# Two-layer transformer sandwich on eight cores: leading passes ahead of the wait for the rest, and a residual folded into one instruction a tile

## The chip, the cores and the metric

The kernel runs on the eight cores of one Trainium2 chip. Every core runs the same program on its own data and none waits for another. The metric is the device time of the slowest core in microseconds (us), lower is better.

A core has five engines with a queue each: TensorE (PE; its weight loads are listed apart as PEld), VectorE (DVE), ScalarE (ACT), GpSimd (POOL) and SyncE (SP), which only starts DMAs here. The engines meet at semaphores: an instruction counts one up when it is done (`then_inc`), and a queue stops at `wait_ge` until the count is reached.

## What is computed

The reference applies four blocks to two batch rows of 1024 tokens with 128 features, each of the form x = x + norm(block(norm(x))):

```python
x = x + _layernorm(_L0_attn_ref(_layernorm(x), ...))   # 16 heads, softmax attention
x = x + _layernorm(_L0_ffn_ref(_layernorm(x), ...))    # sigmoid encoding, router, 8 experts (best 2), decoding
x = x + _layernorm(_L1_attn_ref(_layernorm(x), ...))   # linear attention: (q k^T) v without softmax
x = x + _layernorm(_L1_ffn_ref(_layernorm(x), ...))    # router, 8 experts of width 512 (best 2), gelu
```

The feed-forward part of the first layer begins with

```python
spikes_enc = sigmoid(inputs_embeds @ enc_W + enc_b)    # 128 -> 256
cont = flat @ s2c_W + s2c_b                            # 256 -> 64
```

and the last block's experts with `gelu(einsum('btd,edh->ebth', x, W1) + b1)`.

## The kernel before

A core takes one batch row whole (eight tiles of 128 tokens) up to the linear attention, and from there on its own quarter of it, 256 tokens in two tiles (`OWN_TILES`). The first attention takes the first 370 us or so. What follows it is in `behind_attention`, whose five inner functions `sync`, `tensor`, `scalar`, `vector` and `gpsimd` write each engine's instructions out in order; nothing is reordered by a planner. What a queue does next is thus the order of the lines, and all the rest is the semaphores.

**Products in three passes.** Where exactness matters, a product a @ b is made of rounded leading parts and what they leave: w_hi x_hi + w_hi x_lo + w_lo x_hi, three matmuls that add up in one bank. The leading part of the activations is a copy by ScalarE from the bank with the turned activations (`xT_hi`, line 1728; `x1T_hi`, line 1767). The rest is a subtraction by VectorE, which has to wait for the copy (`xT_lo`, line 1815; `x1T_lo`, line 1951). The leading part and the rest of the encoding weights are made by ScalarE and GpSimd (line 1356, semaphore `split`).

**Encoding.** The 1024 tokens go in two halves p = 0, 1 of 512. TensorE turns each half (`turn_x`, matmuls on line 1378), then `encode(p)` makes two output banks B and C with three passes each (lines 1400 to 1402) once `xT_lo` and `split` are there. ScalarE applies the sigmoid to each bank (line 1671), loading the sigmoid's table first, and TensorE's `condense` (line 1410) takes the sigmoids.

**Linear attention's end.** VectorE has the block's output in `post1`, takes its statistics (lines 1036 and 1039), waits for ScalarE's square root (line 1094), and makes reciprocal and `shift` (-mean times the reciprocal, lines 1101 and 1110, `factors`). `apply` (line 1117, an instruction a tile) writes the normalised tiles, and line 1946 adds them to x. Statistics, root, reciprocal, shift and apply follow again for the next norm, and TensorE turns the result (`turn_own`). `shift` is read by ScalarE in other norms, but not in those of the own tiles.

**Last layer.** `own_hidden(k)` makes chunk c = k mod 4 of expert e = k div 4 in three passes of 256 columns (lines 1565 to 1567), 32 chunks in all, ScalarE applies the gelu, and `own_out(k-2)` follows two chunks behind (line 1577). Between chunks 1 and 2 stands the router product `route_own` (line 1543), which reads the plain copy `x1T` (line 1953). VectorE makes the gates and adds the experts' weighted outputs.

**Keep-warm matmuls.** `keep_warm(nc, m, bank, n)` (line 92) puts n matmuls of 512 columns, whose result nobody reads, into TensorE's queue ahead of waits. Four of them stand between `turn_own` and the wait ahead of the last layer.

**Deferred shifts.** In the first two residual additions a tile's mean isn't subtracted: `add_residual` adds tile times reciprocal to x, an instruction a tile (line 1059), and `own_shifts` (line 1067) keeps the constant for the own tiles in `own_shift`. As a norm doesn't see a constant, it is added only in the last layer, at the fifth expert.

Of the kernel before, what the change touches and what calls it, by code (L numbers as in the profile page):

```python
# [19 lines left out]
ALU = mybir.AluOpType  # L20
# [4 lines left out]
P = 128  # L25
# [10 lines left out]
OWN = 256  # L36
OWN_TILES = OWN // P
# [17 lines left out]
HC = H1 // P  # L55
# [32 lines left out]
def keep_warm(nc, m, bank, matmuls):  # L88


    for _ in range(matmuls):
        nc.tensor.matmul(bank[:, 0:BANK], m.ident_bf[:, :], m.ident_bf[:, :].unsqueeze(1).broadcast_to([P, TILES, P]),  # L92
                         start=True, stop=True)
# [1082 lines left out]
def ffn_weights(m, sb):  # L1176
    w = m.ffn = Buffers()
    w.enc_raw, w.s2c = sb("enc_raw", [P, H0]), sb("s2c", [P, 2, M0])
    w.r1_raw, w.e1_raw = sb("r1_raw", [P, M0]), sb("e1_raw", [P, EXPERTS, P])
    w.r2, w.e2 = sb("r2", [M0, EXPERTS]), sb("e2", [P, EXPERTS, M0])  # L1180
    w.e2_b = sb("e2_b", [P, EXPERTS // 2])
    w.c2s, w.dec = sb("c2s", [P, H0]), sb("dec", [P, 2, P])
    w.enc_b, w.c2s_b = sb("enc_b", [P, 2]), sb("c2s_b", [P, 2])
    w.s2c_b, w.r1_b = sb("s2c_b", [M0, 1]), sb("r1_b", [M0, 1])
    w.e1_b, w.r2_b = sb("e1_b", [P, EXPERTS]), sb("r2_b", [P, EXPERTS])
    w.dec_b, w.ln_g, w.ln_b = sb("dec_b", [P, P]), sb("ln_g", [P, P]), sb("ln_b", [P, P])
    w.qkv_raw, w.wo = sb("qkv_raw", [P, 3, P]), sb("wo", [P, P])
    w.q_b, w.kv_rows = sb("q_b", [P, 1]), sb("kv_rows", [1, 2 * P])
    w.bo, w.wr = sb("bo", [P, P]), sb("wr", [P, EXPERTS])
    w.b1, w.b2 = sb("b1", [P, EXPERTS, HC]), sb("b2", [EXPERTS, P])  # L1190
    m.n = []
    for p in range(2):
        b = Buffers()
        b.stats, b.mv = sb(f"stats_half{p}", [P, TILES, 6]), sb(f"mv{p}", [P, TILES, 2])
        b.rstd, b.shift = sb(f"rstd_half{p}", [P, TILES]), sb(f"shift{p}", [P, TILES])
        b.scaled_var, b.square = sb(f"scaled_var{p}", [P, TILES]), sb(f"square{p}", [P, TILES])
        m.n.append(b)
    m.own_shift = sb("own_shift", [P, 2, OWN_TILES])

# [33 lines left out]
def behind_attention(nc, m, s):  # L1235


    with ExitStack() as ctx:
# [4 lines left out]
        R2 = range(2)  # L1243
# [34 lines left out]
        vk, mix = sb("vk", [P, P]), sb("mix", [P, P])  # L1278
# [21 lines left out]
        def list_of(a, tiles=TILES):  # L1300
            return [a[:, t, 0:P] for t in range(tiles)]
# [73 lines left out]
        def tensor(pe):  # L1375
# [17 lines left out]
                turn(A[p], xn[p], range(TILES)).then_inc(s["x_turned"], 1)  # L1393

            def encode(p):
                pe.wait_ge(s["xT_lo"], p + 1)
                pe.wait_ge(s["split"], 2)
                for j, out in enumerate((B[p], C[p])):
                    cols = slice(j * P, (j + 1) * P)
                    nc.tensor.matmul(out[:, :], enc_hi[:, cols], xT_hi[p][:, :], start=True, stop=False)  # L1400
                    nc.tensor.matmul(out[:, :], enc_hi[:, cols], xT_lo[p][:, :], start=False, stop=False)
                    nc.tensor.matmul(out[:, :], enc_lo[:, cols], xT_hi[p][:, :], start=False, stop=True
                                     ).then_inc(s["encoded"], 1)

            def condense(p):
# [150 lines left out]
                                            start=True, stop=True)  # L1556
                last.then_inc(s["bias1"], 1)

            def own_hidden(k):
                e, c = k // HC, k % HC  # L1560
                wait(pe, s["hidden1"], k - 3)
                if c == 0:
                    pe.wait_ge(s["w1_split"], e + 1)
                out, cols = HID1[c][:, 0:OWN], slice(c * P, (c + 1) * P)
                nc.tensor.matmul(out, w1_hi[:, e, cols], x1T_hi[:, :], start=True, stop=False)
                nc.tensor.matmul(out, w1_hi[:, e, cols], x1T_lo[:, :], start=False, stop=False)
                nc.tensor.matmul(out, w1_lo[:, e, cols], x1T_hi[:, :], start=False, stop=True
                                 ).then_inc(s["hidden1_sum"], 1)

            def own_out(k):  # L1570
# [73 lines left out]
            keep_warm(nc, m, C[0], 3)  # L1644
            turn_own()
            keep_warm(nc, m, C[0], 4)
            pe.wait_ge(s["x1T_lo"], 1)
            for k in range(STEPS1):
                own_hidden(k)
                if k == 1:  # L1650
                    route_own()
                if k == 9:
                    turn_own_gates()
                if k == 11:
                    own_bias()
                if k >= 2:
                    own_out(k - 2)
            for k in (STEPS1 - 2, STEPS1 - 1):
                own_out(k)

# [122 lines left out]
        def vector(dve):  # L1783
# [157 lines left out]
            dve.wait_ge(s["attended"], 1)  # L1941
            ch.link(nc.vector.tensor_tensor(post1[:, :, :], by_tile(A[0], OWN_TILES), over_tiles(w.bo, OWN_TILES), ALU.add))
            norms[0].stats(n[0], list_of(post1, OWN_TILES))
            norms[0].factors(n[0], OWN_TILES)
            ch.link(norms[0].apply(n[0], list_of(post1, OWN_TILES), list_of(xn1, OWN_TILES), range(OWN_TILES)))
            ch.link(nc.vector.tensor_tensor(own, own, xn1[:, :, :], ALU.add))
            norms[0].stats(n[0], list_of(own, OWN_TILES))
            norms[0].factors(n[0], OWN_TILES)
            norms[0].apply(n[0], list_of(own, OWN_TILES), list_of(xn1, OWN_TILES), range(OWN_TILES)).then_inc(s["xn1"], 1)
            dve.wait_ge(s["x1T_hi"], 1)  # L1950
            nc.vector.tensor_tensor(x1T_lo[:, :], A[1][:, 0:OWN], x1T_hi[:, :].bitcast(F32), ALU.subtract
# [10 lines left out]
            for e in range(EXPERTS):  # L1962
                gate = g1.gates[:, :, e:e + 1].broadcast_to([P, OWN_TILES, P])
                dve.wait_ge(s["eout1"], (e + 1) * HC)
                nc.vector.tensor_tensor(part1[:, :, :], by_tile(EOUT1[e % 2], OWN_TILES), gate, ALU.mult
                                        ).then_inc(s["part1"], 1)
                dve.wait_ge(s["part1"], e + 1)
                if e == 0:
                    dve.wait_ge(s["bias1"], 1)
                if e == EXPERTS // 2:  # L1970
                    for t in range(OWN_TILES):
                        nc.vector.tensor_scalar(own[:, t, :], own[:, t, :], own_shift[:, 0, t:t + 1],
                                                own_shift[:, 1, t:t + 1], ALU.add, ALU.add)
                old = by_tile(B[1], OWN_TILES) if e == 0 else mixed1[:, :, :]
                ch.link(nc.vector.tensor_tensor(mixed1[:, :, :], old, part1[:, :, :], ALU.add))
            norms[0].stats(n[0], list_of(mixed1, OWN_TILES))
            norms[0].factors(n[0], OWN_TILES)
            ch.link(norms[0].apply(n[0], list_of(mixed1, OWN_TILES), list_of(final, OWN_TILES), range(OWN_TILES)))
            nc.vector.tensor_tensor(own, own, final[:, :, :], ALU.add).then_inc(s["x_out"], 1)

# [20 lines left out]
w_hi_ready w_out_loaded w_split weighed wv_hi_ready wv_split y_added expert_out gate_rows gates_hi gates_lo hidden_sum outs select gated attended  # L2001
bias1 condensed cont_hi cont_lo dec_bias decode_sum decoded encoded eout1 ffn_dve gap gap1 gates gates1 gates1_T
gates1_turned gates_turned gk gk_made gram gram_sum hidden1 hidden1_sum logits logits1 mix mix_made mixed ones_behind
part1 residual q_sum qT routed router rows rows_made spikes spikes2 split spread stored tanh1 two_rows vk vk_made
w1_hi w1_split w2_loaded w_hi weights weights_T weights_turned wo_ordered x1T x1T_hi x1T_lo x1_turned x2_turned xT2
xT_hi xT_lo x_out x_turned xn1 xn_scalar xn_vector
""".split()
# [79 lines left out]
```

## Time and profile before

| what | value |
| --- | --- |
| median of 3 runs | 489.57 us (488.92 to 489.57) |
| the profiled execution: time | 490.3 us |
| its span on the slowest core, core 1 | 488.5 us |
| spans of the eight cores | 484.7 to 488.5 us |
| PE busy | 461.6 us (94%), 2701 matmuls |
| DVE, ACT, POOL busy | 286.1, 256.8, 314.9 us |

The page and the answers come from one execution, read on core 1. Times in rows are us from the start of the span. A busy TensorE isn't TensorE at its peak, as matmuls overlap and their ends are modelled; where matmuls follow one another, the distance between their starts is the cost. PEclk is the clock that the chip granted to TensorE, 1.00 for 2.4 GHz and 0.50 for 1.2 GHz. An instruction's idle time in brackets is what its engine waited ahead of it, with what ended the wait.

### The profile page before, as it was taken

The page shows a single profiled execution, that of the slowest core. Times are in us where ns is not written, and L with a number is a line of the kernel's source. Part 1 is how long each engine was busy: PE and PEld are TensorE (multiplying, and loading weights), DVE is VectorE, ACT ScalarE, POOL GpSimd, SP SyncE. Part 2 cuts the span into 40 slices and gives each one's busy share as a digit, 9 for nine tenths or more (in the row PEclk, how much of TensorE's full clock was granted, in tenths as well). Part 3 has the DMA queues.
Part 4 walks back from the last instruction along what each step waited for, and adds up shares of the span by engine and source line. Part 5 has one row for each costly group of instructions (what it writes and reads, how often), then busy time and mean ns, then how long its engine had stood idle before and what let it go on. Part 6 is the DMA issues. An engine that isn't in the chain of part 4 may idle for free.

```text
span 488.5 us, 7301 instructions; the slowest of 8 cores (484.7 to 488.5 us)
## 1 busy us (share of the span) xinstructions
PE 461.6 (94%) x2701; PEld 243.8 (50%) x2701; DVE 286.1 (59%) x548; ACT 256.8 (53%) x387; POOL 314.9 (64%) x182
## 2 busy tenths in 40 slices
PE   4989999999999999999999999999998899978995
PEld 2555445454445445454455545545454463534795
DVE  5765654656565655656656665655369436693433
ACT  4764655555555555556455554545534755412554
POOL 4447686786979699698977979888964826000000
PEclk9999999999999999999999999999999979999998
DMA  3200001111020200105011000100003900000000
GB/s 112 39 13 0 2 1 34 27 35 34 0 45 2 33 17 15 35 2 82 2 32 30 8 22 2 34 8 17 22 2 85 256 5 1 2 0 1 1 1 12
DMA packets 30935, 13.07 MB, mean 27 GB/s; under 512 B 17450, under 2 KB 27828, under 8 KB 30900
## 3 DMA queue, kind: packets, MB, share of 16 engines
q1 hardware_dynamic: 30900, 12.60, 11.7%
q8 instruction: 22, 0.36, 0.3%
q14 instruction: 13, 0.11, 0.1%
HBM read 12.34 MB, written 0.19 MB: 26 GB/s over the span
## 4 chain that ended last, share of the span: by engine, by line
PE 85%; DVE 8%; ACT 4%; DMA 1%; issue 1%; POOL 1%; SPq 0%; DVEq 0%; POOLq 0%
PE pv L412 24%; PE scores L391 18%; PE mx L345 10%; PE misc L447 3%; PE misc L323 3%; DVE stats_half L1036 2%; PE misc L422 2%; PE misc L325 2%; PE misc L324 2%; PE A_half L1577 1%; PE scores L397 1%; PE B_half L1577 1%; PE B_half L1453 1%; PE misc L318 1%; PE misc L364 1%; DMA b_qk<-in_L_attn_b_qkv_dram 1%
## 5 line engine op out<-in xcount | busy, mean ns | idle before, releaser
L1026 POOL TENSOR_TENSOR key_sum<-key_sum,probs 128x1024 f32<-128x1024 f32 (+1 forms) x96 | 222.6, 2319 | 22.7 <-ACT probs L642 11.8
L791 DVE TENSOR_REDUCE maxima<-mx 128x2 f32<-128x1024 f32 x120 | 147.0, 1225 | 116.4 <-PE mx L345 116.3
L642 ACT ACTIVATE probs<-scores 128x1024 f32<-128x1024 f32 x128 | 124.4, 1023 | 65.8 <-PE scores L391 50.4
L412 PE MATMUL pv<-probs,v 128*64 128x512 f32 x512 | 123.8, 605 | 0.0
L345 PE MATMUL mx<-ka,q_hi 64*128 64x512 f32 x248 | 63.4, 508 | 0.0
L412 PEld LDWEIGHTS pv<-probs,v 128*64 128x64 f32 x512 | 31.1, 136 | 54.5 <-issue 47.1
L391 PE MATMUL scores<-q_hi,kd_hi 64*128 64x512 f32 x256 | 54.0, 417 | 0.0
L391 PE MATMUL scores<-q_lo,kd_hi 64*128 64x512 f32 x256 | 50.5, 390 | 0.0
L391 PE MATMUL scores<-q_hi,kd_lo 64*128 64x512 f32 x256 | 50.5, 389 | 0.0
L345 PEld LDWEIGHTS mx<-ka,q_hi 64*128 64x128 f32 x248 | 23.4, 185 | 43.3 <-issue 22.5
L1026 POOL TENSOR_TENSOR key_sum<-probs 128x1024 f32<-128x1024 f32 (+1 forms) x16 | 36.9, 2307 | 5.4 <-ACT probs L642 5.4
L1010 POOL TENSOR_TENSOR heads_out<-raw,inv_sum 128x512 f32<-128x512 f32 x14 | 17.9, 1278 | 34.5 <-DMA inv_sum<-inv_sums 34.5
L391 PEld LDWEIGHTS scores<-q_hi,kd_lo 64*128 64x128 f32 x256 | 24.2, 184 | 5.4
L391 PEld LDWEIGHTS scores<-q_lo,kd_hi 64*128 64x128 f32 x256 | 24.2, 185 | 5.1
L391 PEld LDWEIGHTS scores<-q_hi,kd_hi 64*128 64x128 f32 x256 | 24.4, 187 | 3.8 <-ACT probs L642 0.8
L665 ACT COPY row_sum<-misc 128x256 f32<-128x256 f32 x14 | 5.2, 373 | 37.3 <-PE misc L422 37.3
L662 ACT CAST shift<-misc 128x512 bf16<-128x512 f32 x16 | 9.4, 586 | 23.5 <-PE misc L364 23.5
L92 PE MATMUL C_half<-ident_bf 128*128 128x512 bf16 x71 | 17.0, 380 | 4.0 <-DVE own_shift L1067 3.0
L648 ACT COPY raw<-pv 128x512 f32<-128x512 f32 x16 | 9.4, 587 | 19.9 <-PE pv L412 15.7
L323 PE MATMUL misc<-xT_hi,w_hi 128*128 128x512 f32 x32 | 16.2, 508 | 0.0
L447 PE MATMUL misc<-w_out,heads_out 128*128 128x128 f32 x112 | 16.2, 288 | 0.0
L447 PEld LDWEIGHTS misc<-w_out,heads_out 128*128 128x128 f32 x112 | 13.5, 191 | 3.5 <-issue 3.5
(340 smaller groups left out, 645.1 us busy)
## 6 DMA issues: line engine op xcount, KB each, us to landing
inv_sum<-inv_sums SPq DMA_DIRECT2D x28, 128.0 KB, 3.3
w_raw<-in_L_ffn_W_dram SPq DMA_DIRECT2D x8, 256.0 KB, 6.2
w<-in_L_ffn_W_dram SPq DMA_DIRECT2D x8, 256.0 KB, 7.1
w_raw<-in_L_attn_W_qkv_dram SPq DMA_DIRECT2D x8, 128.0 KB, 2.9
sum_cols<-row_sum SPq DMA_DIRECT2D x56, 1.0 KB, 1.7
x<-in_L_attn_data_dram SPq DMA_DIRECT2D x4, 128.0 KB, 3.0
probs<-in_L_attn_W_qkv_dram SPq DMA_DIRECT2D x2, 256.0 KB, 5.6
w_out<-in_L_attn_W_out_dram SPq DMA_DIRECT2D x1, 512.0 KB
```

Source lines behind the costliest of these rows:

```text
L92: nc.tensor.matmul(bank[:, 0:BANK], m.ident_bf[:, :], m.ident_bf[:, :].unsqueeze(1).broadcast_to([P, TILES, P]), start=True, stop=True)
L323: nc.tensor.matmul(out[:, :], w_hi[:, j, :], xT_hi[:, cols], start=True, stop=False)
L324: nc.tensor.matmul(out[:, :], w_lo[:, j, :], xT_hi[:, cols], start=False, stop=False)
L325: return nc.tensor.matmul(out[:, :], w_hi[:, j, :], xT_lo[:, cols], start=False, stop=True)
L345: last = nc.tensor.matmul(out[:, h, :], q_hi[st % 2][HALF[h], tok], ka[st % 2][HALF[h], C[kc]], start=True, stop=True)
L391: last = nc.tensor.matmul(out[:, h, :], keys[b][HALF[h], tok], queries[b][HALF[h], C[c]], start=restart and part == 0, stop=not restart an ...
L412: last = nc.tensor.matmul(pv[HALF[h], :], v[:, kt, cols], probs[:, u % RING, h, :], start=kt == 0, stop=kt == KEY_TILES - 1)
L447: last = nc.tensor.matmul(out[:, tok], heads_out[:, tok], w_out[:, half // 2, :], start=True, stop=True)
L642: nc.scalar.activation(probs[:, u % RING, :, :], scores[u % 2][:, :, :], ACT.Exp, scale=HD ** -0.5).then_inc(s["exp_done"], 1)
L791: nc.vector.tensor_reduce(maxima[:, i // 2, :, i % 2], mx[:, :, :], X, ALU.max).then_inc(s["mx_free"], 1)
L1010: nc.gpsimd.tensor_tensor(heads_out[:, :], raw[:, :], inv_sum[:, :], ALU.mult).then_inc(s["normalised"], 1)
L1026: nc.gpsimd.tensor_tensor(key_sum[half % 2][:, heads, :], old, probs[:, u % RING, heads, :], ALU.add).then_inc(s["keys_added"], 1)
```

## The change

Encoding: the four passes of a half that read only its leading part (w_hi x_hi and w_lo x_hi for both banks) go ahead, behind waits for `xT_hi` and `split`; then comes the wait for `xT_lo` and the two passes that read the rest. Last layer: `own_hidden` is parted into `own_lead` (two passes) and `own_rest` (one). Chunks 0 and 1 have both their leads ahead of the wait for `x1T_lo`, then both rests, then the router product; the other chunks go as before, with the passes in the order hi, lo, hi of the weights.

Linear attention's residual: `apply` and the addition on line 1946 become `add_residual`, and the shift goes into a third row of `own_shift`, which VectorE adds to the first at the second expert. In the three norms of the own tiles `factors` becomes `inverse`, without `shift`.

```diff
-    m.own_shift = sb("own_shift", [P, 2, OWN_TILES])
+    m.own_shift = sb("own_shift", [P, 3, OWN_TILES])
...
             def encode(p):
+                pe.wait_ge(s["xT_hi"], p + 1)
+                pe.wait_ge(s["split"], 2)
+                cols = [slice(j * P, (j + 1) * P) for j in R2]
+                for j, out in enumerate((B[p], C[p])):
+                    nc.tensor.matmul(out[:, :], enc_hi[:, cols[j]], xT_hi[p][:, :], start=True, stop=False)
+                    nc.tensor.matmul(out[:, :], enc_lo[:, cols[j]], xT_hi[p][:, :], start=False, stop=False)
                 pe.wait_ge(s["xT_lo"], p + 1)
-                pe.wait_ge(s["split"], 2)
                 for j, out in enumerate((B[p], C[p])):
-                    cols = slice(j * P, (j + 1) * P)
-                    nc.tensor.matmul(out[:, :], enc_hi[:, cols], xT_hi[p][:, :], start=True, stop=False)
-                    nc.tensor.matmul(out[:, :], enc_hi[:, cols], xT_lo[p][:, :], start=False, stop=False)
-                    nc.tensor.matmul(out[:, :], enc_lo[:, cols], xT_hi[p][:, :], start=False, stop=True
+                    nc.tensor.matmul(out[:, :], enc_hi[:, cols[j]], xT_lo[p][:, :], start=False, stop=True
                                      ).then_inc(s["encoded"], 1)
...
-            def own_hidden(k):
+            def own_lead(k):
                 e, c = k // HC, k % HC
                 wait(pe, s["hidden1"], k - 3)
                 if c == 0:
                     pe.wait_ge(s["w1_split"], e + 1)
                 out, cols = HID1[c][:, 0:OWN], slice(c * P, (c + 1) * P)
                 nc.tensor.matmul(out, w1_hi[:, e, cols], x1T_hi[:, :], start=True, stop=False)
-                nc.tensor.matmul(out, w1_hi[:, e, cols], x1T_lo[:, :], start=False, stop=False)
-                nc.tensor.matmul(out, w1_lo[:, e, cols], x1T_hi[:, :], start=False, stop=True
+                nc.tensor.matmul(out, w1_lo[:, e, cols], x1T_hi[:, :], start=False, stop=False)
+
+            def own_rest(k):
+                e, c = k // HC, k % HC
+                out, cols = HID1[c][:, 0:OWN], slice(c * P, (c + 1) * P)
+                nc.tensor.matmul(out, w1_hi[:, e, cols], x1T_lo[:, :], start=False, stop=True
                                  ).then_inc(s["hidden1_sum"], 1)
...
             keep_warm(nc, m, C[0], 4)
+            pe.wait_ge(s["x1T_hi"], 1)
+            own_lead(0)
+            own_lead(1)
             pe.wait_ge(s["x1T_lo"], 1)
-            for k in range(STEPS1):
-                own_hidden(k)
-                if k == 1:
-                    route_own()
+            own_rest(0)
+            own_rest(1)
+            route_own()
+            for k in range(2, STEPS1):
+                own_lead(k)
+                own_rest(k)
                 if k == 9:
                     turn_own_gates()
                 if k == 11:
                     own_bias()
-                if k >= 2:
-                    own_out(k - 2)
+                own_out(k - 2)
...
             norms[0].stats(n[0], list_of(post1, OWN_TILES))
-            norms[0].factors(n[0], OWN_TILES)
-            ch.link(norms[0].apply(n[0], list_of(post1, OWN_TILES), list_of(xn1, OWN_TILES), range(OWN_TILES)))
-            ch.link(nc.vector.tensor_tensor(own, own, xn1[:, :, :], ALU.add))
+            norms[0].inverse(n[0], OWN_TILES)
+            ch.link(add_residual(nc, n[0], list_of(own, OWN_TILES), list_of(post1, OWN_TILES)))
+            own_shifts(nc, n[0], own_shift[:, 2, :]).then_inc(s["shifted"], 1)
             norms[0].stats(n[0], list_of(own, OWN_TILES))
-            norms[0].factors(n[0], OWN_TILES)
+            norms[0].inverse(n[0], OWN_TILES)
...
+                if e == 1:
+                    dve.wait_ge(s["shifted"], 1)
+                    ch.link(nc.vector.tensor_tensor(own_shift[:, 0, :], own_shift[:, 0, :], own_shift[:, 2, :], ALU.add))
...
             norms[0].stats(n[0], list_of(mixed1, OWN_TILES))
-            norms[0].factors(n[0], OWN_TILES)
+            norms[0].inverse(n[0], OWN_TILES)
```

## Rows read from the trace of the kernel before

**Rows 1.** The page: shares of the span by engine in the chain that ended last

```profile
PE 85%; DVE 8%; ACT 4%; DMA 1%; issue 1%; POOL 1%; SPq 0%; DVEq 0%; POOLq 0%
```

**Rows 2.** Timeline of encoding: start, duration, engine, line, operation, out<-in, idle before

```profile
378.91 0.72 POOL L1356 TENSOR_TENSOR enc_lo<-enc_raw,enc_hi 128x256 fp32r<-128x256 f32 x1 [1.03 <-ACT e_hi L1722]
...
381.09 0.56 ACT L1728 CAST xT_hi_half<-A_half 128x512 fp32r<-128x512 f32 x1
...
381.33 0.63 PE L1378 MATMUL A_half<-ident,xn_half 128*128 128x128 f32 x4 [0.20 <-ACT xn_half L1126]
381.69 0.69 DVE L1815 TENSOR_TENSOR xT_lo_half<-A_half,xT_hi_half 128x512 fp32r<-128x512 f32 x1 [0.90 <-ACT xT_hi_half L1728]
...
382.43 0.51 PE L1400 MATMUL B_half<-xT_hi_half,enc_hi 128*128 128x512 f32 x1 [0.47 <-DVE xT_lo_half L1815]
...
382.60 1.28 ACT L1671 ACT_TABLE_LOAD   x1
...
383.89 0.69 ACT L1671 ACTIVATE spikes_half<-B_half,enc_b 128x512 f32<-128x512 f32 x1
...
384.48 0.68 ACT L1671 ACTIVATE spikes_half<-C_half,enc_b 128x512 f32<-128x512 f32 x1
...
385.41 3.65 PE L1410 MATMUL D_half<-spikes_half,s2c 128*64 128x512 f32 x8
```

**Rows 3.** Timeline of VectorE: four fused additions in the first residual, then linear attention's

```profile
376.23 1.14 DVE L1059 SCALAR_TENSOR_TENSOR x<-y,rstd_half,x 128x128 f32<-128x128 f32 x4
...
450.88 0.16 DVE L1110 SCALAR_TENSOR_TENSOR shift<-mv,rstd_half 128x2 f32<-128x2 f32 x1
450.95 0.60 DVE L1117 TENSOR_SCALAR decoded_half<-post_half,mv,rstd_half 128x128 f32<-128x128 f32 x2
451.59 0.43 DVE L1946 TENSOR_TENSOR x<-x,decoded_half 128x256 f32<-128x256 f32 x1
452.05 0.49 DVE L1036 BATCH_NORM_STATS2 stats_half<-x 128x6 f32<-128x128 f32 x2
```

**Rows 4.** Timeline from the second norm to the router product of the last layer

```profile
453.17 1.28 ACT L1765 ACT_TABLE_LOAD   x1
...
454.11 0.44 PE L1378 MATMUL A_half<-ident,decoded_half 128*128 128x128 f32 x2
...
454.38 1.03 PE L92 MATMUL C_half<-ident_bf 128*128 128x512 bf16 x4
...
454.58 0.37 ACT L1767 CAST x1T_hi<-A_half 128x256 fp32r<-128x256 f32 x1
454.99 0.42 DVE L1951 TENSOR_TENSOR x1T_lo<-A_half,x1T_hi 128x256 fp32r<-128x256 f32 x1 [0.93 <-ACT x1T_hi L1767]
455.33 0.41 DVE L1953 COPY x1T<-A_half 128x256 f32<-128x256 f32 x1
...
455.47 0.39 PE L1565 MATMUL C_half<-x1T_hi,w_hi 128*128 128x256 f32 x1
...
456.29 0.51 PE L1543 MATMUL B_half<-wr,x1T 128*128 128x8 f32 x4
```

**Rows 5.** Last layer by windows: PE, PEld, DVE, ACT, POOL busy (instructions), PEclk, DMA

```profile
460.00:480.00 20.00, 20.00 (x174) 19.69 (x174) 6.37 (x19) 11.49 (x27) 0.00 (x0) 1.00 0.00 1
```

**Rows 6.** Timeline of VectorE, the very last norm

```profile
485.20 0.16 DVE L1110 SCALAR_TENSOR_TENSOR shift<-mv,rstd_half 128x2 f32<-128x2 f32 x1
```

**Rows 7.** Cores with span and clock; the experts' windows 393 to 400, cores 1 and 5

```profile
core 1: 488.5 us, clock 0.990
core 2: 487.8 us, clock 0.988
...
core 5: 485.6 us, clock 0.996
...
393.00:400.00 7.00, 7.00 (x20) 5.10 (x21) 3.53 (x16) 4.21 (x9) 0.42 (x1) 0.51 0.00 0
...
393.00:400.00 7.00, 6.78 (x32) 3.43 (x31) 4.11 (x17) 5.08 (x11) 2.04 (x3) 1.00 0.00 0
```

More of the change, by code:

```diff
@@ L2003 @@
 gates1_turned gates_turned gk gk_made gram gram_sum hidden1 hidden1_sum logits logits1 mix mix_made mixed ones_behind
-part1 residual q_sum qT routed router rows rows_made spikes spikes2 split spread stored tanh1 two_rows vk vk_made
+part1 residual q_sum qT routed router rows rows_made spikes spikes2 split spread shifted stored tanh1 two_rows vk vk_made
 w1_hi w1_split w2_loaded w_hi weights weights_T weights_turned wo_ordered x1T x1T_hi x1T_lo x1_turned x2_turned xT2
```

## The prediction

> **What bounds the kernel now.** I read the page's chain first: 85% of the span hangs on TensorE, 8% on VectorE, 4% on ScalarE [rows 1]. The long attention part is TensorE without a break and the change leaves it alone. So I read the chain in order of time from 378 us on, then the timeline of all engines at the two places that the diff touches, on core 1, the slowest of the eight. There the chain leaves TensorE and passes through short VectorE and ScalarE steps: in encoding, copy of the leading part, subtraction for the rest, then the twelve encoding passes [rows 2]; in the linear attention's end, a norm, the residual, a second norm, the turn, again copy and subtraction, then the last layer [rows 3, 4]. Last I compared cores, for the granted clock [rows 7]. A step on this chain is worth its whole length, but only until the next engine is late.
>
> **Encoding.** Twelve passes start at 382.43, when the rest of the first half is ready, and condensing starts at 385.41 [rows 2]: 2.98 for twelve, of which some 0.12 is the start after the wait, so 0.23 a pass (fewer passes, same pace). The number of passes stays twelve; what moves is the start. The leading part of the first half is ready at 381.09 + 0.56 = 381.65, TensorE is then in the last turn, four matmuls 0.11 apart from 381.33, and free for the next at 381.77 [rows 2]. The wait for the weights' rest (`split`), which now stands ahead of the leading passes, is over: GpSimd had it at 378.91 + 0.72 = 379.63 [rows 2]; without that cover each late us would be a us. Four leading passes run from 381.77 to 382.69; the rest of half 0 was there at 381.69 + 0.69 = 382.38, so nothing waits. Half 1 has its leading part at about 382.6 and its rest at 383.3, and TensorE gets there at 383.15 and 384.07. Encoding would end at 381.77 + 12 x 0.23 = 384.53, 0.88 earlier.
>
> Not all of it is gained, since condensing needs the sigmoids. ScalarE loads the sigmoid's table from 382.60 for 1.28 and starts the first sigmoid at 383.89, and nothing in the change moves this; it ends at 383.89 + 0.69 = 384.58 [rows 2]. That is late next: condensing can't start before 384.62. The second is out at 384.48 + 0.68 = 385.16 [rows 2], while a condensing product takes 3.65 / 4 = 0.9, so only the first is waited for. The gain is 385.41 - 384.62 = **0.79, taken as 0.77** for the start's 0.02. Bounds: 0.65 if the first pass again costs 0.12 more, 0.79 at most. Everything behind (biases, routing, gates, experts, decoding) is ordered by semaphores from here; no DMA or clock time is fixed in it, as the loads of the last layer's weights come long before use.
>
> A rule against this: the Trainium skill, ScalarE: Activation LUTs, section "What ACT_TABLE_LOAD costs", gives a switch of tables 1283 ns and a drain of some 1380 ns more, about 2.66 us. By that figure the first sigmoid could not start before 385.26 and this part's gain would be nothing. The trace shows the 1.28 and a sigmoid right behind it; the row decides, and the page's case is rival 2.
>
> **Linear attention's residual.** Before, behind the reciprocal: shifts at 450.88, two tiles' apply from 450.95 for 0.60, one addition of 0.43 at 451.59, statistics at 452.05 [rows 3]. After: the two fused instructions start where the shifts did, 450.88. Four of this instruction took 1.14 [rows 3], one every 0.263 and 0.35 for the last, so two take 0.61, to 451.49. They are chained, then `own_shifts` (like the shifts, a step of 0.07 before the next can start) and statistics at 451.49 + 0.03 + 0.07 = 451.59. Gain 452.05 - 451.59 = **0.46**. The second norm loses its shifts: its apply starts 0.07 to 0.08 earlier, so the normalised tiles stand 0.54 earlier.
>
> **Start of the last layer.** Three things are to be traced. ScalarE: square root, the table load at 453.17 for 1.28, a small Gelu, the leading copy at 454.58 [rows 4]. It is bound by the table load, so it moves by 0.46 only: copy from 454.12 to 454.49. VectorE's subtraction then ends at 454.99 + 0.42 - 0.46 = 454.95, the plain copy for the router at 455.33 + 0.41 - 0.46 = 455.28. TensorE turns the tiles at 454.11 - 0.54 = 453.57, and behind them stand four keep-warm matmuls: 1.03 for four from 454.38, 0.217 apart [rows 4]; the next can start at 454.38 + 0.87 - 0.54 = 454.71. That is later than the copy's 454.49, so the keep-warm matmuls, not the leading part, set when the leading passes start, and eat 0.2 of the cover that the change wants. Before, six passes went from 455.47 to 456.29, 0.82, of which 0.10 was the start [rows 4]. After: four leading from 454.71 to 455.19 (0.12 each), rests are ready at 454.95, two more to 455.43; the router product needs the plain copy, 455.28, and starts at 455.43. Gain 456.29 - 455.43 = **0.86**, which contains the 0.46 and 0.54 above and is not added to them. Bounds: 0.75 if the start's 0.10 stays, and if ScalarE's copy or the plain copy were 0.2 later than I have it, 0.66; above, 0.95.
>
> Behind that, each step is TensorE's own: the same matmuls in the same number, weights loaded anew for each. The order within a step (hi, lo, hi) costs nothing, as every pass already loads its own weights. The wait for `shifted` at the second expert is for VectorE's own work of 14 us before; the added 128x2 addition, 0.16 and a chain step, lies where VectorE is busy 6.37 of 20 us [rows 5]; bare, it would cost 0.2. The very last norm drops its shifts ahead of the apply at 485.20 [rows 6]: **0.08**.
>
> **Sum.** 0.77 + 0.86 + 0.08 = 1.71. The profiled execution took 490.3 (span 488.5 and 1.8 around it) and would be 488.6; the runs' median is 489.57, 0.7 lower, so I forecast 489.57 - 1.71 = **487.9**, -0.35%. From the bounds: 0.65 + 0.66 + 0 = 1.3 and 0.79 + 0.95 + 0.08 = 1.8, so 487.8 to 488.3, with 0.4 of spread between medians 487.4 to 488.7.
>
> **Rivals.** 1, *the clock helps*: core 1 ran 393 to 400 at 0.51 of the clock with TensorE busy throughout, core 5 the same stretch at 1.00, and they end at 488.5 and 485.6 [rows 7]: the fall costs 2.9. Ahead of it the engine had waited half a us and then done the sixteen small gate products. All work from condensing on now comes 0.8 earlier, and if by that no core falls there, core 2 at 487.8 is slowest, 0.7 less: 487.2, or down to 486 if a core like core 5 sets the end. For it: core 5 escaped with the same work. Against: the stretch itself is unchanged, and the three runs of before lie within 0.65, so some core was probably caught each time. 0.13.
>
> 2, *ScalarE holds encoding*: the sigmoid's table load, or its tail, is late by as much as the start moved. Only 0.86 + 0.08 remain: 488.6. The load is bounded by its row; 0.08.
>
> 3, *the gain is not there*: the leading passes or the fused residual merely move a wait to what was hidden (keep-warm matmuls, table loads) more than I count, and 0.3 to 0.9 is left: 489.0. This is also the case that the change does not do what it says. 0.14.
>
> 4, *slower*: one core takes two clock losses. Core 2 got late by its own falls at the end of attention (487.8 against 485.6, 2.2 more than core 5) and escaped at the gates [rows 7]. If the new timing puts the gates' fall on such a core, it pays 2.9 more: 487.8 + 2.9 - 1.7 = 489.0 of span, 0.5 above core 1's now, so 490.1. It decides only where the slowest core's clock loss grows by more than 1.71. Nothing ties the two falls to each other. 0.10.
>
> **Numbers.** Forecast 0.55, rivals 0.13, 0.08, 0.14, 0.10. The range reaches from most of rival 1 to most of rival 3: 486.8 to 489.3. About 0.2% (1 us) is what a measurement of this kernel can tell from no change. Faster than 488.6: nearly all of the forecast, rival 1, some of rival 2: 0.70. Within: the rest of 2, rival 3, edges: 0.20. Slower: rival 4: 0.10.
>
> **What would show it.** Right: the first encoding pass at the end of the last turn, no wait between leading and rest, condensing 0.04 behind the first sigmoid, statistics right behind the small shift instruction, the first leading pass of the last layer directly behind the fourth keep-warm matmul, and the whole last layer 0.8 to 0.9 nearer to the residual. Wrong: TensorE idle between leading and rest passes, a sigmoid that starts later after its table, a fused instruction well over 0.35, or another pattern of clock falls over the cores, which would outweigh all of it.

## The result, and the profile after

| | before | after |
| --- | --- | --- |
| median, 22 runs each | 489.44 us | 488.29 us |
| ratio of the medians, 95% interval | | 0.9979 (0.9972 to 0.9986) |
| second comparison, another chip (29 and 5 runs) | 490.52 us | 488.21 us |
| its ratio | | 0.9964 (0.9951 to 0.9977) |
| profiled execution: time, slowest span | 490.3, 488.5 (core 1) | 487.91, 486.0 (core 4) |

The changed kernel is faster, by 1.0 us (0.21%) on the first chip and 1.8 us (0.36%) on the second; 1.71 was forecast. In some executions of most kernels, before's too, the cores of a die run at 0.81 of the full clock for a hundred us or so and end 10 us late or more; ratios leave these executions out, and the tables of cores below leave out cores with a mean clock under 0.98.

Encoding in the timeline of after, core 4, against [rows 2]:

```profile
382.98 0.56 ACT L1738 CAST xT_hi_half<-A_half 128x512 fp32r<-128x512 f32 x1
383.22 0.63 PE L1378 MATMUL A_half<-ident,xn_half 128*128 128x128 f32 x4 [0.19 <-ACT xn_half L1126]
...
383.60 0.49 PE L1400 MATMUL B_half<-xT_hi_half,enc_hi 128*128 128x512 f32 x1
...
383.93 0.39 PE L1401 MATMUL B_half<-xT_hi_half,enc_lo 128*128 128x512 f32 x1
...
384.49 1.28 ACT L1681 ACT_TABLE_LOAD   x1
...
384.62 0.39 PE L1404 MATMUL B_half<-xT_lo_half,enc_hi 128*128 128x512 f32 x1
...
385.79 0.69 ACT L1681 ACTIVATE spikes_half<-B_half,enc_b 128x512 f32<-128x512 f32 x1
...
386.25 0.40 PE L1404 MATMUL C_half<-xT_lo_half,enc_hi 128*128 128x512 f32 x1
...
386.58 3.65 PE L1412 MATMUL D_half<-spikes_half,s2c 128*64 128x512 f32 x8
```

TensorE passes from the turn to the leading passes and on to the rests without a stop. Against the leading copy, condensing starts 386.58 - 382.98 = 3.60 behind; before it was 385.41 - 381.09 = 4.32 [rows 2]. Gain 0.72. The first sigmoid ends at 385.79 + 0.69 = 386.48, and TensorE's last pass frees the engine at 386.25 + 0.23 = 386.48 too: the two end together. The first pass costs 0.10 more than the others (383.60 to 383.93, where they are 0.23 apart), as it did before, which is one of the prediction's bounds.

The residual and the start of the last layer, same core, against [rows 3, 4]:

```profile
449.10 0.17 DVE L1101 RECIPROCAL rstd_half<-rstd_half 128x2 f32<-128x2 f32 x1 [0.36 <-ACT rstd_half L1094]
449.31 0.61 DVE L1059 SCALAR_TENSOR_TENSOR x<-post_half,rstd_half,x 128x128 f32<-128x128 f32 x2
449.95 0.16 DVE L1067 SCALAR_TENSOR_TENSOR own_shift<-mv,rstd_half 128x2 f32<-128x2 f32 x1
450.03 0.48 DVE L1036 BATCH_NORM_STATS2 stats_half<-x 128x6 f32<-128x128 f32 x2
...
452.28 1.03 PE L92 MATMUL C_half<-ident_bf 128*128 128x512 bf16 x4
...
452.54 0.35 ACT L1777 CAST x1T_hi<-A_half 128x256 fp32r<-128x256 f32 x1
452.93 0.42 DVE L1961 TENSOR_TENSOR x1T_lo<-A_half,x1T_hi 128x256 fp32r<-128x256 f32 x1 [0.97 <-ACT x1T_hi L1777]
452.96 0.47 PE L1567 MATMUL C_half<-x1T_hi,w_hi 128*128 128x256 f32 x1
...
453.86 0.51 PE L1545 MATMUL B_half<-wr,x1T 128*128 128x8 f32 x4
```

From the start of the fused instructions to the statistics it takes 450.03 - 449.31 = 0.72; before, from the shifts, 452.05 - 450.88 = 1.17 [rows 3]: 0.45. From there to the router product 453.86 - 449.31 = 4.55, before 456.29 - 450.88 = 5.41 [rows 3, 4]: 0.86 in all. In the very last norm

```profile
482.58 0.17 DVE L1101 RECIPROCAL rstd_half<-rstd_half 128x2 f32<-128x2 f32 x1 [0.36 <-ACT rstd_half L1094]
482.78 0.60 DVE L1117 TENSOR_SCALAR post_half<-decoded_half,mv,rstd_half 128x128 f32<-128x128 f32 x2
```

the apply stands where the shifts stood, 0.20 behind the reciprocal, where it was 485.28 - 485.00 = 0.28: 0.08 less. So the path is 0.72 + 0.86 + 0.08 = 1.66 shorter.

The spans of the cores differ by more than that. Those of after, with the mean clock:

```profile
core 0: 486.0 us, clock 0.992
...
core 3: 483.3 us, clock 0.993
core 4: 486.0 us, clock 0.989
...
```

The timeline of core 0 at the gates and at the spreading product behind the experts:

```profile
391.26 2.20 PE L1425 MATMUL A_half<-r,router_half 64*128 64x8 f32 x16
393.40 0.79 PE L1434 MATMUL D_half<-cont_half,e_hi 128*128 128x512 f32 x1
393.99 0.63 PE L1435 MATMUL D_half<-cont_half,e_lo 128*128 128x512 f32 x1
...
415.30 1.12 PE L1476 MATMUL C_half<-mixed,c2s 128*128 128x512 f32 x2
```

One window on core 0 and on core 3 (columns as in [rows 5], PEclk third from the end):

```profile
391.00:396.00 5.00, 5.00 (x24) 4.23 (x23) 2.52 (x11) 2.91 (x5) 0.18 (x1) 0.68 0.00 0
...
391.00:396.00 5.00, 5.00 (x28) 3.61 (x29) 3.08 (x14) 3.60 (x9) 0.00 (x0) 1.00 0.00 0
```

Core 0's TensorE is at the lower level, 1.2 GHz, from 392.80 for 3.41 us (a *fall* of the clock from here on), and an experts' pass takes 0.63 there instead of 0.39; core 3, with the same work, keeps 2.4 GHz. The spreading product starts 415.30 - 391.26 = 24.04 behind the gates' first product on core 0. On core 3 it starts

```profile
390.13 1.95 PE L1425 MATMUL A_half<-r,router_half 64*128 64x8 f32 x16
...
412.63 1.12 PE L1476 MATMUL C_half<-mixed,c2s 128*128 128x512 f32 x2
```

22.50 behind, so a fall of 3.41 us at this place costs 1.54. Before, on core 1, with its fall of 6.8 us:

```profile
391.70 2.41 PE L1423 MATMUL A_half<-r,router_half 64*128 64x8 f32 x16
...
417.27 1.12 PE L1474 MATMUL C_half<-mixed,c2s 128*128 128x512 f32 x2
```

That is 25.57, so a long fall costs 3.07. Some of it comes back: in every profile the cores with a long fall at the gates lack the fall of 3.41 us between 430 and 436 that nearly all the others have. From the gates' first product to the end of the span it is 96.8 on cores 1 and 6 of before and 94.1 on cores 0 and 5, a net cost of 2.7.

### The profile page after: what moved, and what is told of

It reads as the page before. It is cut to its first block, busy times and chain, and to the rows that moved or that the text cites. A ratio compares the mean times of both kernels' runs of the same rounds, so it can differ in the third digit from the quotient of the medians.

```text
span 486.0 us, 7300 instructions; the slowest of 8 cores (483.3 to 486.0 us)
## 1 busy us (share of the span) xinstructions
PE 462.9 (95%) x2701; PEld 243.9 (50%) x2701; DVE 285.3 (59%) x546; ACT 256.6 (53%) x387; POOL 315.2 (65%) x182
## 4 chain that ended last, share of the span: by engine, by line
PE 86%; DVE 8%; ACT 3%; issue 1%; POOL 1%; DMA 1%; SPq 0%; DVEq 0%; POOLq 0%
PE pv L412 24%; PE scores L391 18%; PE mx L345 10%; PE misc L447 3%; PE misc L323 3%; PE misc L422 2%; PE C_half L92 2%; PE misc L325 2%; PE misc L324 2%; DVE stats_half L1036 2%; PE A_half L1583 2%; PE scores L397 1%; PE B_half L1583 1%; PE B_half L1455 1%; PE misc L318 1%; PE misc L364 1%
## 5 line engine op out<-in xcount | busy, mean ns | idle before, releaser
L345 PEld LDWEIGHTS mx<-ka,q_hi 64*128 64x128 f32 x248 | 23.4, 185 | 42.9 <-issue 22.5
L92 PE MATMUL C_half<-ident_bf 128*128 128x512 bf16 x71 | 18.7, 408 | 3.5 <-DVE own_shift L1067 3.0
```

The costliest lines, as they stand in the source:

```text
L345: last = nc.tensor.matmul(out[:, h, :], q_hi[st % 2][HALF[h], tok], ka[st % 2][HALF[h], C[kc]], start=True, stop=True)
```

## The experiments

Three kinds of reading were used: distances in the timeline (the path), the granted clock of every core (where falls begin and end), and the spans of all cores in all runs. Undisturbed cores are those that lose nothing to a fall, apart from the one between 430 and 436; the earliest tenth of the cores is taken for them.

**Parts alone, and the whole again.** Kernel 1 is before with the new `encode`; kernel 2 before with the new order in the last layer; kernel 3 before with all that the diff does on VectorE; kernel 0 is the changed kernel.

```diff
 # kernel 1: encode() as in the change          kernel 2: own_lead(), own_rest() as in the change
 # kernel 3: before's encode() and own_hidden(), and
-            norms[0].factors(n[0], OWN_TILES)
-            ch.link(norms[0].apply(n[0], list_of(post1, OWN_TILES), list_of(xn1, OWN_TILES), range(OWN_TILES)))
-            ch.link(nc.vector.tensor_tensor(own, own, xn1[:, :, :], ALU.add))
+            norms[0].inverse(n[0], OWN_TILES)
+            ch.link(add_residual(nc, n[0], list_of(own, OWN_TILES), list_of(post1, OWN_TILES)))
+            own_shifts(nc, n[0], own_shift[:, 2, :]).then_inc(s["shifted"], 1)
...
```

> The changed kernel again, beside before on one chip. Theory P (the path alone): every core is 1.65 us earlier, since the trace of after shows condensing 0.72 nearer to the leading copy, the router product 0.85 nearer to the residual's reciprocal, and the last apply 0.08 earlier; so cores without a clock loss on the path and the slowest core both move by 1.65. Theory C (the clock): cores of equal clock pattern move by 1.65, but the slowest of eight by 0.8 to 1.3 only, because its clock loss in after is larger than in before by what is missing; then the slowest core of before should most often not be one with the 6.8 us fall at the gates (488.5) but one near 487.6.

> Encoding's part alone. Theory P: condensing starts 0.72 earlier against ScalarE's leading copy (3.60 where before has 4.32), all else as before; time -0.7 us, ratio 0.9985. Theory C: the same 0.72 in the trace, but the time of the slowest core may move by anything from 0 to -1.5. If the sigmoid's table held encoding: no move.

> The last layer's leading passes alone, residual as before. The four keep-warm matmuls end their issue at about 0.87 after the first, so the leads start there and not at the copy's end: router product 0.32 earlier against the start of the turn, at most; without that limit it would be 0.47 (copy to subtraction). Theory P: time -0.3 us, ratio 0.9994, hardly to be told from 1. Theory C: anything within 0.5 of that.

> The residual in one instruction a tile and the three dropped shifts alone. Statistics 0.46 nearer to the reciprocal, the turn 0.54; ScalarE's table load lets only 0.46 through to the leading copy, and the last norm gives 0.08: time -0.54 us, ratio 0.9989. Theory P: within 0.2 of that. Theory C: the trace shows the 0.54, the slowest core something else by up to 0.5.

| kernel | ratio to before (95%) | path, in the timeline | span of a core: 10%, median, 90% | cores |
| --- | --- | --- | --- | --- |
| before | 1 | | 484.8, 485.9, 488.5 | 565 |
| changed | 0.9964 (0.9951 to 0.9977) | -1.66 | 483.1, 485.2, 486.4 | 255 |
| 1, encoding | 0.9990 (0.9972 to 1.0009) | condensing 3.60 behind the copy: -0.72 | 484.0, 486.5, 487.6 | 87 |
| 2, last layer | 0.9996 (0.9982 to 1.0011) | reciprocal to router 2.78, was 3.11: -0.33 | 484.3, 485.2, 488.0 | 84 |
| 3, residual | 0.9978 (0.9965 to 0.9991) | reciprocal to router 5.11, was 5.61: -0.50, and -0.08 at the end | 484.2, 485.3, 487.2 | 88 |

(The spans are those of all executions of these kernels in the study, before's from four chips, the changed kernel's from three.) The path's gains are the expected ones, each alone; these are the lines for kernel 2 (core 0) and kernel 3 (core 0), with before's reciprocals at 453.18 and 450.68 and its router product at 456.29 [rows 4]:

```profile
449.74 0.17 DVE L1101 RECIPROCAL rstd_half<-rstd_half 128x2 f32<-128x2 f32 x1 [0.36 <-ACT rstd_half L1094]
...
452.52 0.51 PE L1543 MATMUL B_half<-wr,x1T 128*128 128x8 f32 x4
```

```profile
447.52 0.17 DVE L1101 RECIPROCAL rstd_half<-rstd_half 128x2 f32<-128x2 f32 x1 [0.36 <-ACT rstd_half L1094]
...
452.63 0.51 PE L1543 MATMUL B_half<-wr,x1T 128*128 128x8 f32 x4
```

The earliest tenth of the cores shows these gains: -0.8, -0.5, -0.6, and -1.7 together (0.1 less each for kernels 1 to 3 against before on their own chip, where it has 484.7). The medians don't: with the new encoding alone more than half of all cores are later than before's median, 486.5 against 485.9. That speaks for theory C in this form: encoding's gain brings a new loss to cores that had none. The times don't decide it: kernel 0 is 1.8 us faster, as theory P has it and more than theory C's 0.8 to 1.3, from four executions, and the ratio of kernel 1 leaves 0.72 and nothing both open. Theory C's other half, that before's slowest core is mostly near 487.6, is half true: on this chip the slowest span is 487.3 to 487.9 in nine executions and 488.1 to 489.4 in twelve.

**Is it the gates' time?** Kernel 6 puts three keep-warm matmuls between the changed encoding and condensing.

```diff
             for stage in (encode, condense):
+                if stage is condense:
+                    keep_warm(nc, m, D[0], 3)
                 for p in R2:
                     stage(p)
```

> The changed kernel with three keep-warm matmuls between encoding and condensing: condensing and all behind it come 0.65 later again, TensorE busy meanwhile, passes still in the new order. Theory C (it is the time of the gates that counts): the cores' clock at the gates is again as in before, no 3.41 us falls, at most one or two cores with 6.8 us. Rival (the new order of the passes itself, with leading parts first, changes the clock): 3.41 us falls in 2 to 4 cores remain.

Measured: 488.80 us in the profiled execution, and 498.29 in the other one, which has cores with a mean clock of 0.955 and isn't used. On core 2, condensing stands 0.75 behind the first keep-warm matmul, so the later stage is back at before's distance:

```profile
385.15 0.82 PE L92 MATMUL D_half<-ident_bf 128*128 128x512 bf16 x3
385.90 3.65 PE L1412 MATMUL D_half<-spikes_half,s2c 128*64 128x512 f32 x8
```

No core of eight has a fall at the gates; all take 22.5 from gates to spreading. Kernel 7 below delays the gates by a wait of TensorE instead of by matmuls, to 0.72 later than before, and none of its eight cores falls there either, so it isn't the added matmuls that keep kernel 6's clock up.

Here are the falls that begin between 388 and 400, in all profiled executions, on cores that weren't at the 0.81 of the clock there:

| kernels | cores | no fall | 3.41 us | 6.8 us |
| --- | --- | --- | --- | --- |
| gates at before's distance: before, 2, 3, 9 | 32 | 29 | 0 | 3 |
| gates 0.72 earlier: changed (three times), 1, 4 | 30 | 15 | 11 | 4 |
| earlier and delayed again: 6 | 8 | 8 | 0 | 0 |
| delayed by 1.44: 7 | 8 | 8 | 0 | 0 |
| earlier, wait filled: 5, 11 | 16 | 14 | 2 | 0 |
| earlier, filled and split: 8 | 4 | 4 | 0 | 0 |

The falls of 6.8 us begin 1.32 to 1.50 behind the gates' first product, those of 3.41 us 1.54 to 2.03 behind it. So a tenth of the cores were caught at before's distance, each paying 3.07 there, and half are at the earlier one, most of them paying 1.54. The chips don't explain it: on the one where kernels 0 to 3 ran it is 1 core of 16 at before's distance (2, 3) and 9 of 14 at the earlier one (0, 1). Which core is caught stays open. The start of the gates alone doesn't tell: in the first profile of the changed kernel core 1 (gates at 390.42) falls, and cores 3 and 6 (390.13 and 390.76) don't.

The change also took a loss away that no profile of before shows. Among before's cores 84 of 565 have a mean clock of 0.986 or less, with a median span of 488.6, and such a core is the slowest in 23 of the 48 executions whose cores all have 0.98 or more. In 17 of these there are two or more of them on one die. All eight cores of before's profile lie above, and of the changed kernel's cores only 2 of 255 are so low. Of kernel 9, which has before's encoding, it is 0 of 40 on a chip where before has 29 of 99, so it isn't the new encoding alone that takes the loss away. Two kinds of trace look like it. On cores 6 and 7 of kernel 2 (0.985 and 0.981) the clock is at 0.81 for 27 us in the last layer, from 459.7 and 459.5 on, and from the spreading product to the end they take 74.6 and 74.4, where core 0 takes 71.2. On cores 1 and 6 of kernel 7 (0.983 and 0.986) the falls at 434.0 and 432.5 last 6.83 us, where the other cores' falls in this place last 3.41. Which of them before's cores have, and what in the change ends it, isn't shown. The time of the slowest core is thus not accounted for by the path and the gates alone.

**Encoding's worth in the whole.** Kernel 9 is the changed kernel with before's `encode`, beside the changed kernel (10).

> The changed kernel once more, as the reference for the two beside it. Undisturbed cores 1.65 us below those of before; slowest core 1.0 to 2.0 below; where it comes out in that depends on how many cores of before lose 3.1 us at the gates in these executions.

> The changed kernel with encoding as before, so last layer's leading passes and residual together. Undisturbed cores: 0.85 + 0.08 = 0.93 below before and 0.72 above the changed kernel. If encoding's gain arrives whole in the time, this kernel is 0.7 us slower than the changed one; if the gates' clock loss of 1.55 takes it back, no slower than 0.3; and in this kernel the falls at the gates are those of before (some cores with 6.8 us, none with 3.41).

Each has only one time that can be compared, 489.16 (10) and 488.85 (9), so there is no ratio. Of the cores (40 of kernel 9; the changed kernel's as above): 10% 483.7 against 483.1, median 484.8 against 485.2, 90% 486.7 against 486.4. Encoding gives 0.6 to the earliest cores and 0.3 to the late ones, and costs the middle one 0.4. In kernel 9's profile no core falls at the gates. That the middle core loses encoding's gain again is thus seen twice, here and in kernel 1. How much of it reaches the time isn't settled: kernel 1's interval reaches from 1.4 us faster to 0.4 slower.

**What is late next in encoding.** Kernel 7 adds one table load of ScalarE.

```diff
                 nc.scalar.copy(xT_hi[p][:, :], A[p][:, :]).then_inc(s["xT_hi"], 1)
+            nc.scalar.activation(m.w_raw[:, 0, 0:1], m.eps[:, 0:1], ACT.Gelu)
```

> The changed kernel with one more table load of ScalarE (a Gelu of one column) between the leading copies and the first sigmoid. If ScalarE's table load is what is late next in encoding: first sigmoid 1.4 later (1.28 + 0.12), condensing 1.4 later, from 3.60 to 5.0 behind the first leading copy. If TensorE's own passes set condensing with room to spare, less than 1.4, by that room. Before had 0.79 of room.

Its one time is 490.32 us. Core 4, timeline:

```profile
380.86 0.56 ACT L1738 CAST xT_hi_half<-A_half 128x512 fp32r<-128x512 f32 x1
...
382.37 1.28 ACT L1739 ACT_TABLE_LOAD   x1
...
383.66 0.20 ACT L1739 ACTIVATE w_raw<-eps 128x1 f32<-128x1 f32 x1
...
383.87 1.28 ACT L1681 ACT_TABLE_LOAD   x1
...
385.17 0.69 ACT L1681 ACTIVATE spikes_half<-B_half,enc_b 128x512 f32<-128x512 f32 x1
...
385.90 3.65 PE L1412 MATMUL D_half<-spikes_half,s2c 128*64 128x512 f32 x8 [1.39 <-ACT spikes_half L1681]
```

The sigmoid is 385.17 - 380.86 = 4.31 behind the leading copy, where it was 2.81: 1.50 later. Condensing is 5.04 behind, where it was 3.60: 1.44 later, and TensorE waits 1.39 for it. So there are 0.06 of room: ScalarE's table load is what is late next, and time taken from the passes alone would give nothing more. Each load takes 1.28 and the next activation starts right behind it (382.37 + 1.28 = 383.65, and 383.66).

**Keep-warm matmuls ahead of the last layer.** Kernel 4 takes the four of them away.

```diff
             turn_own()
-            keep_warm(nc, m, C[0], 4)
             pe.wait_ge(s["x1T_hi"], 1)
```

> The changed kernel without the four keep-warm matmuls behind the turn of the own tiles. If they set the start of the last layer's leading passes: second leading pass 0.28 behind the end of the leading copy instead of 0.37, router product about 0.1 nearer to the residual. If the leading copy sets it: no difference. If the clock needs them: a fall in the last layer's first us on some cores.

Core 2, timeline:

```profile
448.35 0.17 DVE L1101 RECIPROCAL rstd_half<-rstd_half 128x2 f32<-128x2 f32 x1 [0.36 <-ACT rstd_half L1094]
...
451.79 0.35 ACT L1776 CAST x1T_hi<-A_half 128x256 fp32r<-128x256 f32 x1
...
452.19 0.38 PE L1567 MATMUL C_half<-x1T_hi,w_hi 128*128 128x256 f32 x1 [0.50 <-ACT x1T_hi L1776]
452.42 0.28 PE L1568 MATMUL C_half<-x1T_hi,w_lo 128*128 128x256 f32 x1
...
453.01 0.59 PE L1545 MATMUL B_half<-wr,x1T 128*128 128x8 f32 x4
```

From the reciprocal to the router product it is 4.66, and with the keep-warm matmuls 453.86 - 449.10 = 4.76: they cost 0.10. The four cores with a mean clock over 0.98 show no fall in the last layer but the one just ahead of the end, which the cores of every kernel have. The kernel's one time, 496.25, comes from cores with a mean clock of 0.952 to 0.957 and isn't used.

**Against the fall at the gates.** Kernel 5 fills TensorE's wait ahead of the second routing; kernel 8 also puts an expert between the gates' two halves; kernel 11 is 5 with three instead of four keep-warm matmuls behind the turn.

```diff
 # 5, 8, 11
             for p in R2:
+                if p == 1:
+                    keep_warm(nc, m, B[0], 2)
                 route(p)
                 expert_hidden(0, p)
 # 8
-            for p in R2:
-                gate(p)
-            for e in range(2, EXPERTS):
+            gate(0)
+            expert_hidden(0, 2)
+            gate(1)
+            for e in range(3, EXPERTS):
                 expert_hidden(0, e)
```

> The changed kernel with two keep-warm matmuls in TensorE's wait of 0.48 us ahead of the second half's routing. Theory C (the change moved the gates 0.72 earlier, into the part of the clock's pattern where a fall comes 1.5 to 2.1 us after the gates' start, costs 1.55 and lasts 3.41): with the wait filled, the cores whose first fall would come 1.3 to 2.1 us after the gates begin have none; no core shows a fall between 388 and 400, all take 22.5 us from the gates to the spreading product, and the time is 0.3 to 1 us below the changed kernel. Rival (the gates' small products alone bring the clock down, whatever stands ahead of them): as many falls as before, 3 or 4 cores in 8, time as the changed kernel's. Path itself: no change, since 2 x 0.22 fits in 0.48.

> The changed kernel with the wait ahead of the second routing filled by two keep-warm matmuls and with one expert's two passes between the two halves' gate products, so that the sixteen small products come eight and eight. If their long row brings the clock down, no core shows a fall at 388 to 400, and the slowest core is 0.3 to 0.8 us below the changed kernel's; path: the logits come 0.46 later, of which about 0.35 is cover, so +0.1 to +0.2 on undisturbed cores. Rival (splitting doesn't help): falls as in the changed kernel and 0.1 to 0.2 slower.

> The changed kernel with the wait ahead of the second routing filled by two keep-warm matmuls, and three instead of four keep-warm matmuls behind the turn of the own tiles. Path: 0.10 less than the changed kernel, so undisturbed cores at 483.0 and 1.75 below before. Clock: fewer of the cores lose 1.55 at the gates than in the changed kernel (median core below 484.5 instead of 485.2). Time 1.8 to 2.5 us below before, ratio 0.995 to 0.9965. If the fill does nothing for the clock, the median core stays at 485.1 and the ratio at 0.9965.

| kernel | ratio to before (95%) | span of a core: 10%, median, 90% | cores |
| --- | --- | --- | --- |
| changed | 0.9964 (0.9951 to 0.9977) | 483.1, 485.2, 486.4 | 255 |
| 5, wait filled | 0.9998 (0.9932 to 1.0065) | 483.1, 484.0, 486.1 | 62 |
| 8, and gates split | none | 483.5, 484.0, 486.4 | 28 |
| 11, filled, three keep-warm | 0.9969 (0.9957 to 0.9980) | 483.3, 484.0, 486.4 | 96 |

The fill takes 1.2 us from the median core, and most of the falls. All of them had been expected to go, but kernels 5 and 11 have one each among eight cores, 1.87 and 1.95 behind the gates' start. Kernel 8 shows none on the four cores with a mean clock over 0.98, but the split costs 0.45 (22.95 from gates to spreading), not the 0.1 to 0.2 that I expected. Kernel 5's ratio is wide because one of the four times in it, 494.67, comes from cores with a mean clock of 0.957 and 0.958; the other three are 487.44 to 488.27, where before, on that chip, has 487.66 to 491.08. Kernel 8 has one time to compare, 488.80.

The time doesn't follow the median core. Kernel 11 is at 488.46 us, 1.5 below before instead of the expected 1.8 to 2.5, and its ratio is no better than the changed kernel's: the slowest of eight cores is now mostly one with a mean clock of 0.989 (in 10 of the 12 executions), and cores of that kind come late to the gates in its profile. Some of its spans, and core 1's window:

```profile
core 0: 483.5 us, clock 0.997
core 1: 487.3 us, clock 0.989
...
core 4: 485.7 us, clock 0.989
...
```

```profile
393.00:400.00 7.00, 7.00 (x32) 5.21 (x33) 3.53 (x16) 4.96 (x10) 0.14 (x1) 0.76 0.00 0
```

Cores 4 and 6 had two falls at the end of the attention (359.1 and 372.7 on core 4) and reach the gates 1.9 and 2.2 later than core 0. Only 1.6 of that is the falls' price: on a matmul just ahead of them, at 349, the two are 0.2 and 0.6 late already. Core 1 had a fall at 370.6 and one at the gates, which it reaches 1.8 late; 1.1 of this it had at 349 already, and 0.7 came with the fall at 370.6. Core 3 had a fall at 370.6 too and lost nothing by it. No kernel of the study is shown to beat the changed one.

## Why the prediction came out as it did

The time, 488.29, lies in the range and on the forecast side, with a gain of 1.0 on one chip and 1.8 on the other where 1.71 stood. The path was forecast rightly, and the step from the path to the time was not.

- *Encoding, 0.77*: measured 0.72. The mechanism held: the passes start at the end of the turn, and ScalarE's table load is next. The term was 0.05 too large; the first pass's 0.10 was only in the bounds.
- *Rival 2*: it had the right engine, as ScalarE's table load leaves 0.06 of room, but not the price. Kernel 7's second load added 1.50 to the sigmoid, 1.28 of it the load and 0.20 the small Gelu. The Trainium skill, ScalarE: Activation LUTs, section "What ACT_TABLE_LOAD costs", counts a drain of about 1.38 on top of the load's 1.28 for a switch of tables. This trace agrees with the 1.28 and has no room for the drain; the measurement decides.
- *Residual, 0.46*: measured 0.45. *Start of the last layer, 0.86 with it*: measured 0.86. The keep-warm matmuls cost 0.10 there, where I wrote that they eat 0.2 of the cover. *Last norm, 0.08*: measured 0.08.
- *The sum*: 1.66 measured on the path and 1.7 on the earliest tenth of the cores, for 1.71.
- *From the path to the time*: this is the step that failed. I carried the sum over to the slowest core and held against rival 1 that the stretch at the gates itself is unchanged. It is, but it comes 0.72 earlier, and by that the falls there went from 3 in 32 cores to 15 in 30, the new ones of the short kind. Kernels 6 and 7, which delay it again, have 0 in 16. That the gain was 1.0 to 1.8 all the same, near the sum, is in part luck: with the new losses at the gates there went others, behind mean clocks of 0.986 or less, that were in no row and had set before's time in 23 of 48 executions.
- *Rival 1*, the clock helps: in the first profile of the changed kernel it looks half true. No core has the long fall, cores 0 and 1 have the short one, and beside core 0 the slowest is core 4, late from the attention as I had named it (both 486.0; the time is 487.91, rival 1 had 487.2). Over all profiles the long falls are as frequent as before, 4 in 30 against 3 in 32, and the short ones came on top. The prices were too high as well: the long fall takes 2.7 of the span, not 2.9, and of core 2's lateness of 2.2, which I put down to its falls in the attention, 1.6 is theirs.
- *Rival 4*, a core with both kinds of loss: not in the changed kernel's first profile. Core 1 of kernel 11, 487.3 and 3.8 above the earliest cores of its execution, has a fall at the end of the attention and one at the gates, but its falls explain only some 2.3 of the 3.8.
- *Rival 3* did not happen: no wait moved to what was hidden.

Two things are not settled. One is why no core falls for 3.41 us at the gates at before's distance. The other is whether the chips differ at all: the two intervals overlap, from 0.9972 to 0.9977. Before's median differs by 1.1 between them and the changed kernel's by 0.1, so if they differ, it is in before.

## What to carry to other kernels

Where a result is a leading part and a rest, the passes that need only the leading part can run while the rest is made. The gain is the shorter of two things, the wait removed and the room to what is late next: here a table load on ScalarE, with 0.06 us of room left, and in the last layer keep-warm matmuls that fill more than the shortened wait, by 0.10. With a slowest-of-eight metric, sum the path for an undisturbed core, and treat the clock of the others as a second distribution: a stage moved by less than 1 us took another share of the cores to the lower level, and a change can add such losses in one place while others go. Look at all cores' spans, not at the slowest one's trace alone.

## What the runs showed of the hardware

The granted clock depends finely on when thin work comes, here sixteen matmuls of 8 columns. The same gate products, behind the same wait of about 0.48 us, were followed by a fall on 3 of 32 cores at one time, on 15 of 30 when they came 0.72 earlier, and on none of 16 when they were delayed again or further. The fall is 3.41 or 6.8 us long and costs 1.54 or 3.07 up to the spreading product, within 0.1 on every core. Two keep-warm matmuls in that wait made falls rarer (2 of 16), at no cost on the path. Splitting the products into two groups besides, with an expert between them, cost 0.45; its 0 of 4 cores can't tell it from the fill alone.
